# Four graph layers: products in row tiles and in more PSUM banks, and matmuls that nobody reads

## The diff under test

Products 2 and 3 of layers 2 and 3 go to two banks of `psK`, which the lower four sums also use, and are issued ahead of the sums; the sums are split in an upper half ahead of the root products and a lower half behind them, and VectorE waits for all eight before the first `run` of a group. Products and the final update read only the 32 or 64 rows of the weights that are not zero. The six unread products in layer 2 become four at the end of a group; layers 1 and 4 get four between the halves of the sums and six behind them; layer 3 gets none. After layer 1, 800 unread products follow its last sums.

```diff
--- before.py
+++ after.py
@@ -202,6 +202,7 @@
         psT = psX[:, 0:512]
         psP = [psX[:, 512:1024], psX[:, 1024:1536]]
         psR = psX[:, 1536:2048]
+        product_at = psP + [psK[:, 0:512], psK[:, 512:1024]]
         raw = [psR[:, 256 + i * P:256 + (i + 1) * P] for i in range(2)]
         psQ = [psX[:, 0:1024], psX[:, 1024:2048]]
 
@@ -518,41 +519,76 @@
             count(1)
             pe.wait_ge(kept, 2)
 
+            def spin(n):
+                for _ in range(n):
+                    nc.tensor.matmul(psT[:, 256:512], ident[:, :], keep[0][:, 0:256], start=True, stop=True)
             for l in range(4):
                 e = ed[l]
                 if l == 1:
                     pe.wait_ge(expanded, 1)
                 if l == 1:
-                    parts = [(0, W1[:, m * 512:(m + 1) * 512]) for m in range(4)]
+                    parts = [(0, 32 * m, 32, W1[:, m * 512:(m + 1) * 512]) for m in range(4)]
                 elif l == 2:
-                    parts = [(s, W2[s][:, q * 288:(q + 1) * 288]) for s in range(2) for q in range(2)]
+                    parts = [(s, 64 * q, 64, W2[s][:, q * 288:(q + 1) * 288]) for s in range(2) for q in range(2)]
                 elif l == 3:
-                    parts = [(0, W3[:, m * 512:(m + 1) * 512]) for m in range(2)]
+                    parts = [(0, 64 * m, 64, W3[:, m * 512:(m + 1) * 512]) for m in range(2)]
                 else:
                     parts = []
                 n = len(parts)
 
+                def sums_of(q, tiles):
+                    par = q % 2
+                    for t in tiles:
+                        o = t // 2 * 512 + t % 2 * BW
+                        nc.tensor.matmul(psK[:, o:o + BW], at_lo[par][:, t * P:(t + 1) * P],
+                                         spread[par][:, t * BW:(t + 1) * BW], start=True, stop=True)\
+                            .then_inc(e["summed"], 1)
                 def sums(i, k, half, first=False):
 
                     q = i * RING + (k - 1)
-                    par = (k - 1) % 2
                     if half == 0:
                         pe.wait_ge(e["spread"], q + 1)
                         pe.wait_ge(e["lo"], q + 1)
                     if not first:
                         pe.wait_ge(e["run"], q * G + (4 * half + 4 - G))
-                    for t in range(4 * half, 4 * half + 4):
-                        o = t // 2 * 512 + t % 2 * BW
-                        nc.tensor.matmul(psK[:, o:o + BW], at_lo[par][:, t * P:(t + 1) * P],
-                                         spread[par][:, t * BW:(t + 1) * BW], start=True, stop=True)\
-                            .then_inc(e["summed"], 1)
+                    sums_of(q, range(4 * half, 4 * half + 4))
+                def late_product(g, m):
+                    s, row, high, w = parts[m]
+                    if g == 1:
+                        pe.wait_ge(e["used"], m + 1)
+                    elif g > 1:
+                        pe.wait_ge(e["run"], (g - 2) * G + 2 * (m - 1))
+                    nc.tensor.matmul(psK[:, (m - 2) * 512:(m - 2) * 512 + w.shape[1]],
+                                     featT[row:row + high, s * P:(s + 1) * P], w[row:row + high, :],
+                                     start=True, stop=True).then_inc(e["prod"], 1)
+                def upper_sums(g):
+                    pe.wait_ge(e["spread"], g)
+                    pe.wait_ge(e["lo"], g)
+                    if g > 1:
+                        pe.wait_ge(e["run"], (g - 1) * G)
+                    sums_of(g - 1, range(4, 8))
+                def lower_sums(g):
+                    for b in range(2):
+                        pe.wait_ge(e["used"], g * n + 3 + b)
+                        sums_of(g - 1, (2 * b, 2 * b + 1))
 
                 def product(i, k, m, first):
                     g = i * RING + k
-                    s, w = parts[m]
-                    if m >= 2 or not first:
-                        pe.wait_ge(e["used"], g * n + (m - 1))
-                    nc.tensor.matmul(psP[m % 2][:, 0:w.shape[1]], featT[:, s * P:(s + 1) * P], w,
+                    s, row, high, w = parts[m]
+                    if not first:
+                        pe.wait_ge(e["used"], (g - 1) * n + (m + 1))
+                    nc.tensor.matmul(psP[m % 2][:, 0:w.shape[1]], featT[row:row + high, s * P:(s + 1) * P],
+                                     w[row:row + high, :],
                                      start=True, stop=True).then_inc(e["prod"], 1)
 
                 def root_rows(i, k):
@@ -582,17 +618,24 @@
                         nc.tensor.transpose(psT[:, (k % 2) * P:(k % 2 + 1) * P], rows[k][:, :], ident[:, :])\
                             .then_inc(e["bandT"], 1)
                         pe.wait_ge(e["bandS"], g + 1)
-                        for m in range(n):
+                        for m in range(2):
                             product(i, k, m, first)
-                            if l == 1 and m == 1:
-
-                                for _ in range(6):
-                                    nc.tensor.matmul(psT[:, 256:512], ident[:, :], W3[:, 0:256], start=True, stop=True)
+                    if n == 4:
+                        for m in range(2, 4):
+                            late_product(g, m)
+                        if not first:
+                            upper_sums(g)
                         if l == 2:
                             root_products(i, k, first)
-                    if not first:
+                        if not first:
+                            lower_sums(g)
+                        if l == 1:
+                            spin(4)
+                    elif not first:
                         sums(i, k, 0, second)
+                        spin(4)
                         sums(i, k, 1, second)
+                        spin(6)
 
                 for k in range(RING):
                     group(0, k, k == 0, k == 1)
@@ -601,6 +644,9 @@
                         group(i, k)
                 sums(ROUNDS, 0, 0)
                 sums(ROUNDS, 0, 1)
+                if l == 0:
+                    spin(800)
                 if l == 1:
                     pe.wait_ge(late_in, LATE)
                     nc.tensor.matmul(psR[:, 0:256], mlinT[0:D, :], upd[0:D, :], start=True, stop=True)\
@@ -645,8 +691,9 @@
                         pe.wait_ge(up["used"], c * QUADS + (q - 1))
                     for j in range(2):
                         b, m = q // 2, 2 * (q % 2) + j
-                        k = nc.tensor.matmul(psQ[q % 2][:, j * 512:(j + 1) * 512], rt[:, b * P:(b + 1) * P],
-                                             W4[:, m * 512:(m + 1) * 512], start=True, stop=True)
+                        two = slice(32 * m, 32 * m + 32)
+                        k = nc.tensor.matmul(psQ[q % 2][:, j * 512:(j + 1) * 512], rt[two, b * P:(b + 1) * P],
+                                             W4[two, m * 512:(m + 1) * 512], start=True, stop=True)
                     k.then_inc(up["prod"], 1)
 
             sum_rows(0)
@@ -1108,7 +1155,11 @@
                     q = i * RING + (k - 1)
                     par = (k - 1) % 2
                     for t in range(G):
-                        if t % 4 == 0:
+                        if l in (1, 2):
+                            if t == 0:
+                                dve.wait_ge(e["summed"], q * G + G)
+                        elif t % 4 == 0:
                             dve.wait_ge(e["summed"], q * G + (t + 4))
                         if t == 0 and not first and not second:
                             dve.wait_ge(run_out[par], i * 32 + (PAST_OUT[l] + 16 * ((k - 1) // 2)))
@@ -1142,7 +1193,7 @@
                         for m in range(4):
                             dve.wait_ge(e["prod"], g * 4 + (m + 1))
                             V.tensor_tensor(prod[:, m * 512:(m + 1) * 512].rearrange("p (u o k) -> p u o k", o=D, k=D),
-                                            psP[m % 2].rearrange("p (u o k) -> p u o k", o=D, k=D),
+                                            product_at[m].rearrange("p (u o k) -> p u o k", o=D, k=D),
                                             v3(basis)[:, 2 * m:2 * m + 2, None, :].to_broadcast([P, 2, D, D]),
                                             ALU.mult).then_inc(e["used"], 1)
                         dve.wait_ge(e["used"], g * 4 + 4)
@@ -1156,7 +1207,7 @@
                             at = field(l, k, D_REV if side else D_FWD, A9)[:, 4 * q:4 * q + 4, None, :]
                             V.tensor_tensor(prod[:, m * 288:(m + 1) * 288]
                                             .rearrange("p (u o t) -> p u o t", o=HALF, t=A9),
-                                            psP[m % 2][:, 0:288].rearrange("p (u o t) -> p u o t", o=HALF, t=A9),
+                                            product_at[m][:, 0:288].rearrange("p (u o t) -> p u o t", o=HALF, t=A9),
                                             at.to_broadcast([P, 4, HALF, A9]), ALU.mult).then_inc(e["used"], 1)
```

## What the kernel has to compute

```python
edge_index = jnp.stack([src, dst])
h = jnp.maximum(_layernorm(x), 0)
x = x + clip(h + segment_sum(h[src] * edge_weight[:, None] * w, dst) + h * self_loop_weight, 0, 1)   # layer 1
h = jnp.maximum(_layernorm(x), 0)
x = x + segment_sum(sum_k t[:, k, None] * (h[dst] @ W[k]), src)             # layer 2, 16 basis products t
h = jnp.maximum(_layernorm(x), 0)
x = x + concat(edgeconv(h, src, dst, n), edgeconv(h, dst, src, r))          # layer 3, see below
h = jnp.maximum(_layernorm(x), 0)
m = silu(einsum('ei,ej,ijh->eh', h[dst], edge_attr_8, W_msg_tp) * c1) @ W_msg_lin * c2
agg = segment_sum(m, src)
x = x + h + silu(einsum('ni,nh,ihk->nk', h, agg, W_upd_tp) * c3) @ W_upd_lin * c2   # layer 4

def edgeconv(x, a, b, p):            # hn = relu(layernorm(x) * g + b)
    w = (edge_attr_8 @ We + be).reshape(-1, 16, 8)
    return segment_sum(einsum('ei,eio->eo', hn[a], w), b) + hn @ Wr + bias
```

## Baseline

| | |
|---|---|
| time, median of 3 runs | 4893.94 us (4888.94 to 4895.62) |
| the profiled execution | 4888.06 us, span 4886.3 us, mean granted clock 0.714 |
| busy: PE, PEld, DVE, ACT, POOL | 2212.1, 1516.4, 2882.3, 1187.7, 2829.5 us |
| chain that ended last | DVE 27%, issue 23%, PE 21%, another core or an unknown queue 12%, POOL 10% |
| gathers, POOL L459 | 1792 of 944 ns, idle before them 1594.5 us |
| final update, DVE L1254 | 196 of 1216 ns, idle before them 56.2 us, behind PE L648 |

### Its profile

One profiled execution on the slowest core, in us unless ns is written; L12 is line 12 of the kernel. 1 busy time (PEld: TensorE's weight loads), 2 busy tenths in 40 slices (PEclk: granted clock), 3 DMA queues, 4 the chain that ended last, 5 costly groups with the idle time before them and its releaser, 6 DMA issues.

```text
span 4886.3 us, 28724 instructions
## 1 busy us (share of the span) xinstructions
PE 2212.1 (45%) x7442; PEld 1516.4 (31%) x7442; DVE 2882.3 (59%) x4329; ACT 1187.7 (24%) x2942; POOL 2829.5 (58%) x2799
## 2 busy tenths in 40 slices
PE   1210024344310000588887126766642455546998
PEld 0000013233210000355555025555531333334444
DVE  8303924444410015588888857777775556656997
ACT  0000112222202001243343224444422223322111
POOL 4777866656677772566564046555514555554776
PEclk7555556667655555799999557777765777778999
DMA  5000122222411011122224312222342222224110
GB/s 157 8 9 8 44 50 88 80 82 85 79 28 29 19 26 58 53 85 86 85 86 75 101 51 85 83 80 87 80 106 77 77 77 77 85 76 82 36 31 23
DMA packets 200521, 321.19 MB, mean 66 GB/s; under 512 B 83898, under 2 KB 166698, under 8 KB 199971
## 3 DMA queue, kind: packets, MB, share of 16 engines
q1 hardware_dynamic: 112848, 265.61, 15.3%
q0 software_dynamic: 82368, 21.64, 7.1%
q10 hardware_dynamic: 5140, 32.09, 1.7%
HBM read 66.90 MB, written 252.21 MB: 65 GB/s over the span
## 4 chain that ended last, share of the span: by engine, by line
DVE 27%; issue 23%; PE 21%; another core or an unknown queue 12%; POOL 10%; SPq 4%; ACT 1%; DMA 1%; DVEq 0%; POOLq 0%
DVE work L1119 12%; POOL edges_by_dst L443 9%; PE psX L648 6%; PE psX L555 6%; PE psK L546 6%; DVE psX L1149 2%; SPq L404 2%; SPq L405 2%; DVE work L1101 2%; DVE natD L1144 2%; PE psX L571 1%; POOL rows L459 1%; DVE natD L1172 1%; DVE psX L1165 1%
## 5 line engine op out<-in xcount | busy, mean ns | idle before, releaser
L459 POOL DMA_INDIRECT rows<-table,rec x1792 | 1692.0, 944 | 1594.5 <-issue 510.5
L1119 DVE SCALAR_TENSOR_TENSOR work<-work,keep,psK 128x224 f32<-128x224 f32 x1792 | 801.4, 447 | 843.9 <-remote 614.0
L546 PE MATMUL psK<-work 128*128 128x224 f32 x3584 | 915.1, 417 | 763.7 <-DVE work L1119 401.5
L546 PEld LDWEIGHTS psK<-work 128*128 128x128 f32 x3584 | 806.4, 231 | 926.0 <-issue 663.7
L555 PE MATMUL psX<-natD 128*128 128x512 f32 (+1 forms) x1120 | 612.1, 681 | 675.9 <-ACT natD L766 212.8
L746 ACT ACTIVATE work<-iota,rec 128x128 f32<-128x128 f32 x1792 | 546.1, 391 | 671.5 <-remote 314.0
L443 POOL DMA_INDIRECT edges_by_dst<-natD,pos x391 | 441.4, 1129 | 184.7 <-issue 127.6
L555 PEld LDWEIGHTS psX<-natD 128*128 128x128 f32 x1120 | 238.9, 236 | 904.0 <-issue 301.2
L443 POOL DMA_INDIRECT edges_by_src<-natS,pos x391 | 398.5, 1019 | 128.9 <-issue 128.9
L1101 DVE TENSOR_TENSOR work<-at_hi,psX 128x1792 f32<-128x1792 f32 x224 | 452.2, 2019 | 6.1 <-ACT psX L788 0.3
L648 PE MATMUL psX<-natD,work 128*128 128x512 f32 x784 | 339.9, 592 | 1.0 <-ACT work L824 1.0
(11 more groups left out here) (144 smaller groups left out, 2338.5 us busy)
## 6 DMA issues: line engine op xcount, KB each, us to landing
scan<-work SPq DMA_DIRECT2D x224, 896.0 KB
rows<-table,rec POOLq DMA_INDIRECT x1792
table<-h ACTq DMA_DIRECT2D x28, 896.0 KB, 3.6
work<-scan SPq DMA_DIRECT2D x168, 112.0 KB, 2.0
rec<-edges_by_dst SPq DMA_DIRECT2D x112, 84.0 KB
natD<-scan SPq DMA_DIRECT2D x56, 112.0 KB, 2.0
edges_by_dst<-natD,pos POOLq DMA_INDIRECT x391
edges_by_src<-natS,pos POOLq DMA_INDIRECT x391
```

The lines of the kernel that those rows point to most:

```text
L459: pool.indirect_dma_start(out=rows[k][:, u * D:(u + 1) * D], out_offset=None, in_=table.ap(), in_offset=bass.IndirectOffsetOnAxis(ap=rec[k ...
L546: nc.tensor.matmul(psK[:, o:o + BW], at_lo[par][:, t * P:(t + 1) * P], spread[par][:, t * BW:(t + 1) * BW], start=True, stop=True)\
L1119: V.scalar_tensor_tensor(acc[par][:, t * BW:(t + 1) * BW], was, keep[s][:, bass.ds(q * G + t, 1)], psK[:, o:o + BW], ALU.mult, ALU.add).th ...
```

## Measured

Slower: a run takes 7.7% more time than it did.

The changed kernel takes 5281.09 us (median of 10 runs, 5225.51 to 5293.71), the kernel before 4894.78 us in the same comparison: a ratio of 1.0774, 95% interval 1.0742 to 1.0807. It is slower by 386 us. The profiled execution took 5250.31 us, with a span of 5248.6 us.

What follows compares the result with a forecast made beforehand. The prediction took gathers as a floor only and VectorE's waits as on the path in the second layer; gains of 35, 60, 20, 15 us and nothing for the 800 sum to 130 us, giving 4764 us, range 4660 to 4870.

Steps and rivals of the forecast that it cites:

- run while only GpSimd's scatters matter: nothing: Behind the first layer: the 800 unread products run while only GpSimd's scatters matter, so they change the time by nothing.
- 20 us of gain from unread products in the first and fourth layer: First and fourth layer: unread products may raise clocks of 0.65 and 0.75; 20 us together, limited by gathers, stores, TensorE occupancy.
- 35 us of gain forecast for buffers of their own for products 2 and 3: Second layer: multiplies lose 82.6 us, mostly behind products 2 and 3 waiting for a buffer; own buffers gain 35 us.
- 60 us of gain forecast: Third layer: of 92.9 us before the multiplies and 53.7 us before the reductions, 60 us go; root products and upper sums remain.
- 15 us of gain forecast for row tiles: Final update: row tiles can at most remove the 56.2 us VectorE waits for TensorE; 15 us taken.
- The way to slower that was named: Faster second layer drives GpSimd into first layer's 14.1 us a group: 1.9 us more in 56 groups, 5000 us; slower 0.09.

## Review

### Why the prediction was wrong

Forecast were 4764 us (4660 to 4870), faster; measured were 5281.09 us against 4894.78 us.

- **The main cause of the outcome is the number of instructions in the unread products: while GpSimd issues indirect DMAs without a gap, TensorE gets through only one in 1.40 us, and what is left then is paid behind it.** The 1.40 us hold for a mix of weight loads and matmuls of 256, 224 or 128 columns; else unread products take about 0.11 us an instruction. With every unread product taken out, the rest of the change takes 4875.42 us against 4886.10 us for the kernel before, ratio 0.9988 (0.9960 to 1.0016).
- **The step that failed first: the 800 products "run while only GpSimd's scatters matter: nothing".** It asked where they stand in the program, not how fast TensorE gets through instructions there. Added alone to the kernel before they cost 245 us (5120.33 us against 4875.69 us, one run): beside the scatters TensorE does 215 of 3200 instructions in 300 us, and the second layer's first product waits for the rest. Without them the changed kernel's loss falls from 386 to 173 us (5049.09 us against 4875.69 us).
- **The second failed step: 20 us of gain from unread products in the first and fourth layer.** The clock did rise, from 0.65 to 0.73 and from 0.75 to 0.86 in the stretches read. But forty more instructions a group make the first layer's tail under the scatters cost 100.7 us a group instead of 45.0, and the gathers end 53 us later (1397.7 against 1344.8 us). With the first layer's ten products a group out as well, the loss falls by another 106 us (4942.69 us against 4875.69 us); with those of the second and fourth layer out too, nothing is left of it (4875.42 us against 4886.10 us). The profile before had shown the price already: its chain of waits has pieces of 44.5 us named "issue" in the first layer's tail, one for each group of 32 TensorE instructions, and I did not ask what they were.

```profile
1351.26 44.49 issue
1396.09 44.55 issue
```

- **Second layer, 35 us of gain forecast for buffers of their own for products 2 and 3: none is seen.** VectorE's idle time before the multiplies fell from 82.6 to 29.2 us, yet without any unread product the layer takes 694 us in one trace against 683 us. The wait moved: without the unread products 39.5 us stand before the running sums in 47 groups (17.1 us in 53 before), and both waits together are 1.9 us a group, as before. The row that the forecast read doesn't tell products 2 and 3 from products 0 and 1. That the lower clock is the reason isn't shown: at 0.90 and at 0.79 the layer took 732 and 735 us. Whether the new order of sums and products or something else takes back the gain was not isolated.
- **Third layer, 60 us of gain forecast.** The layer takes 669 us without unread products, and 673 to 696 us in the four traces of kernels that have them elsewhere, against 706 us before: the direction was right, the term is 10 to 37 us. The multiplies no longer wait for products (92.9 us to 1.4 us in the changed kernel), but the reductions behind them wait longer (53.7 to 162.1 us), in part for the root products.
- **Final update, 15 us of gain forecast for row tiles: a loss of 24 us.** VectorE's wait for TensorE grew from 56.2 to 78.8 us over the run:

```profile
L1305 DVE TENSOR_TENSOR natS<-psX,h 128x1024 f32<-128x1024 f32 x196 | 238.3, 1217 | 78.8 <-PE psX L695 78.8
```

  Row tiles came with a granted clock of 0.62 to 0.64 where it had been 0.99; with all 128 rows it was 0.97, and the update took 416 us instead of 440. In a kernel without the 800 and the first layer's unread products, going back to all 128 rows made the third and fourth layer 54 and 31 us longer, at clocks that differ by 0.01, and the whole 70 us (5013.04 against 4942.69 us), so row tiles are a gain there. The trace shows two products of different row tiles running together: of a pair one starts 0.02 us behind the other.

```profile
2311.98 0.70 PE L590 MATMUL psX<-natD 32*128 32x512 f32 x2 [0.37 <-ACT natD L813]
2312.00 0.70 PE L566 MATMUL psK<-natD 32*128 32x512 f32 x2
```

  The Trainium skill says the same in "TensorEngine Tiling (Array Packing)", section Key Properties: tiles work independently and can run matmuls in parallel; this trace agrees.
- **The way to slower that was named**, a second layer driven into the first layer's pattern of 14.1 us a group, did not come about: that layer still gathers 80 in 122 us. The pattern was read from one stretch with 69 gathers; the stretches of 122 us on either side hold 79. An unbroken stream of GpSimd's DMAs was the right place to look, but in the first layer and behind it.

Put together, each kernel against the kernel before of its own comparison: the loss of 386 us falls by 213 us without the 800 products, by 106 us without the first layer's, and by 78 us without those of the second and fourth layer, and so is gone. What is left of the change gains 10 to 37 us in the third layer and loses 24 us in the update; what it does in the second and fourth layer lies within the spread of the traces.

### What to carry to other kernels

Work that nobody reads is free only where its engine can be done with it before it is next needed; so price it by instructions at the rate that the profile shows in that very stretch, not at the engine's pace elsewhere. Where the chain of waits shows long pieces of "issue" that repeat, divide them by the number of the engine's instructions in one turn before adding any. And a wait that is taken away before one instruction has to be looked for before the next: the layer's own time decides, not the idle time of the line.

### What the runs showed of the hardware

- TensorE gets through one instruction in 1.40 us while GpSimd streams indirect DMAs: the time of a group divided by its instructions is 1.41, 1.40 and 1.40 us for 32, 72 and 112 of them. The clock isn't the reason: in that stretch of the changed kernel it is at its lower level (0.50), where an unread matmul takes 0.58 us, and the next starts 2.80 us after it. The state lasts past the last scatter (1923.3 us) until 1949.96 us, and comes again while the second layer's first gathers stream: only 31 instructions are done from 2088 to 2113 us.
- TensorE isn't alone in it. In the kernel before, ScalarE starts its activations 1.39 us apart on average from 1492 to 1547 us, where the ones just before came 0.2 to 0.7 us apart.
- What comes late is what the other engines wait for, and TensorE can run ahead of it. In the first layer's tail of the kernel before it starts eight matmuls and their weight loads in 3.4 us and then sits idle for 19 us:

```profile
1350.95 3.36 PE L546 MATMUL psK<-work 128*128 128x224 f32 x8 [16.94 <-DVE work L1119]
1371.42 1.90 DVE L1119 SCALAR_TENSOR_TENSOR work<-work,keep,psK 128x224 f32<-128x224 f32 x4 [17.88 <-remote]
1373.47 3.33 PE L546 MATMUL psK<-work 128*128 128x224 f32 x8 [19.16 <-DVE work L1119]
```

  VectorE's running sums for the first of these bursts, which by the code wait for the count of these sums and for VectorE's own work alone, start at 1393.83 us, 39.5 us after the burst's end. In the changed kernel the counts of the finished sums arrive 5.60 us apart, four instructions, and 82 to 88 us after their matmuls started (1455.61 to 1465.64 us, counted at 1537.17 to 1553.97 us). So the same price shows at TensorE's starts in the one kernel and only behind them in the other.
- What holds the instructions or their signals back no run here shows. Fetching them isn't slow. The Trainium skill, "Runtime: NRT & Kernel Launch", section Instruction fetch mechanics, says that an engine's instructions are streamed in blocks of 16 KiB, 256 instructions, and calls the cost of passing from block to block "mostly hidden". The trace agrees on both: the instruction queue q8 carries 60 packets of 0.98 MB in all before and 88 of 1.44 MB after, and the two fetched during the scatters of the changed kernel, at 1457.6 and 1812.2 us, take 1.02 and 0.96 us each. They lie 355 us apart because 256 instructions last that long there.
- Every execution here comes with its recorded span and clock. Whether an instruction costs the same when nothing is recorded no run tells.
- Row tiles of 32 rows in the final update go with a granted clock of 0.62 to 0.64, between its two levels; all 128 rows go with 0.97 to 0.99.
